# Moving the layernorm of the late slices from VectorE to GpSimd, and gathering a split into one place

### What is the reference?

```python
x = x + attn_a(layernorm(x))   # 16 heads; softmax(q k^T / 4) over the keys; see below
x = x + ffn(layernorm(x))
x = x + attn_b(layernorm(x))   # inside one block of 256 values per head
x = x + ffn(layernorm(x))

def attn_a(x):
    q, k, v = split(x @ w_in.T + b_in)
    att = softmax(einsum('blhd,bmhd->blmh', q, k) * scale, axis=2)
    opt = einsum('blmh,blhd->blhd', att, v)   # v is that of the row itself
    return opt @ w_out.T + b_out

def ffn(x):      # square(relu(x W_fc^T)) W_proj^T, then five spiking steps, spikes counted / 5
    ...
```

### What does the change do?

VectorE's `slice_norm` (two operations of 128x256 for each slice) goes; GpSimd's `slice_rstd` becomes `slice_norm` and does them too. GpSimd's call moves from the middle of the iteration to its end. `first_part` and `other_parts`, which stood before the FFN normalisation and at the end of the iteration, become `step_split`, one stretch behind the FFN normalisation. On VectorE the statistics of the next slice move from chunks 14 and 16 to chunks 17 and 19.

```diff
--- before.py
+++ after.py
@@ -982,15 +982,6 @@
                     stand_alone(dve, (s_stats, SLS * u + s + 1))
                     v.bn_aggr(s_mv[:, s, :], s_stat[:, s, :]).then_inc(s_aggr, 1)
 
-            def slice_norm(u):
-                dve.wait_ge(s_rstd, 2 * u + 2)
-                need(dve, s_tr, u)
-                dve.wait_ge(s_aggr, SLS * u + SLS)
-                for s in range(SLS):
-                    last = v.tensor_scalar(s_n[:, s, :], s_x[:, u % 2, s, :], s_mv[:, s, 0:1], s_rs[:, s:s + 1],
-                                           ALU.subtract, ALU.mult)
-                last.then_inc(s_xn, 1)
-
             stats(0)
             norm(0)
             stats(1)
@@ -1006,7 +997,6 @@
                 split(j)
             slice_stats(0)
             slice_aggr(0)
-            slice_norm(0)
 
             def ffn_stats_of(n, par, done, count):
                 dve.wait_ge(done, count)
@@ -1113,12 +1103,10 @@
                     if i3 is not None:
                         out_stats(i3, r3, c)
                     if u is not None and u + 1 < NSL:
-                        if c == 14:
+                        if c == 17:
                             slice_stats(u + 1)
-                        if c == 16:
+                        if c == 19:
                             slice_aggr(u + 1)
-                        if c == 25:
-                            slice_norm(u + 1)
             iterations(dve, phase_a)
 
 
@@ -1403,14 +1391,20 @@
             for g in range(NE):
                 group_rstd(g)
 
-            def slice_rstd(u):
+            def slice_norm(u):
 
                 stand_alone(pool, (s_aggr, SLS * u + SLS))
                 g_.tensor_scalar(s_var, s_mv[:, :, 1], EPS, 0.0, ALU.add, ALU.add).then_inc(s_rstd, 1)
                 pool.wait_ge(s_rstd, 2 * u + 1)
                 g_.tensor_tensor(s_rs, s_var, power[:, 0:SLS], ALU.pow).then_inc(s_rstd, 1)
 
-            def first_part(w):
+                stand_alone(pool, (s_rstd, 2 * u + 2), (s_tr, u))
+                for s in range(SLS):
+                    last = g_.tensor_scalar(s_n[:, s, :], s_x[:, u % 2, s, :], s_mv[:, s, 0:1], s_rs[:, s:s + 1],
+                                            ALU.subtract, ALU.mult)
+                last.then_inc(s_xn, 1)
+
+            def step_split(w):
 
                 if w < NE - 1:
                     stand_alone(pool, (g_qd, 2 * w + 2), (s_stored, steps_stored(w)))
@@ -1419,13 +1413,11 @@
                 g_.tensor_scalar(s_parts[:, 0, :, :], s_f, 1.0, 0.0, ALU.mult, ALU.add).then_inc(s_split, 1)
                 pool.wait_ge(s_split, 4 * w + 1)
                 g_.tensor_tensor(s_res, s_f, s_parts[:, 0, :, :], ALU.subtract).then_inc(s_split, 1)
-
-            def other_parts(w):
                 stand_alone(pool, (s_split, 4 * w + 2))
                 g_.tensor_scalar(s_parts[:, 1, :, :], s_res, 1.0, 0.0, ALU.mult, ALU.add).then_inc(s_split, 1)
                 pool.wait_ge(s_split, 4 * w + 3)
                 g_.tensor_tensor(s_parts[:, 2, :, :], s_res, s_parts[:, 1, :, :], ALU.subtract).then_inc(s_split, 1)
-            slice_rstd(0)
+            slice_norm(0)
 
             def normalise(n, which, got, step, dst, src, free, count):
 
@@ -1564,10 +1556,10 @@
                     normalise(i3, 1, qkv_mv, qkv_step, xn2, xout[:, 1 - par, :], qkv_tr, i3).then_inc(qkv_xn, 1)
                 if i2 is not None:
                     spikes(i2, i2, par, 2, 3)
-                if w is not None:
-                    first_part(w)
                 if i1 is not None:
                     normalise(i1, 0, ffn_mv, ffn_step, xn[:, :], xin[:, 1 - par, :], ffn_tr, i1).then_inc(ffn_xn, 1)
+                if w is not None:
+                    step_split(w)
                 if i2 is not None:
                     spikes(i2, i2, par, 4, 5)
                 if head0(it):
@@ -1576,8 +1568,6 @@
                     weigh_q(0, 0, 0)
                 if i3 is not None:
                     split_kv(i3)
-                if u is not None and u + 1 < NSL:
-                    slice_rstd(u + 1)
                 if i1 is not None:
                     square(i1, 0)
                 if i2 is not None:
@@ -1588,8 +1578,8 @@
                     spikes(i2, i2, par, 8, LIF_OPS)
                     need(pool, qkv_xn, i2 - 1)
                     result(i2, i2, par, x2_stored[par], 8 * (i2 - par))
-                if w is not None:
-                    other_parts(w)
+                if u is not None and u + 1 < NSL:
+                    slice_norm(u + 1)
                 if head0(it):
                     half_distance(0, 0, 1)
             iterations(pool, phase_a)
```

### What does the profiler show before the change?

The page is one execution under the profiler, slowest core; times in us unless marked ns, Lnnn a source line. Parts: engine busy times, 40 slices in busy tenths (PEclk is TensorE's granted clock), DMA queues, the critical chain, the costliest instruction groups (busy, mean ns, idle before and its releaser), DMA issues. The chain is left out here.

```text
span 2835.2 us, 42632 instructions
## 1 busy us (share of the span) xinstructions
PE 2390.1 (84%) x11933; PEld 1006.4 (35%) x12160; DVE 2526.4 (89%) x2606; ACT 2555.3 (90%) x4721; POOL 1281.6 (45%) x1897
## 2 busy tenths in 40 slices
PE   5788888878778777777888999999999899999995
PEld 2244444434334433443332233333233233233333
DVE  5799999999999999999979999999989899999991
ACT  2899999999999999999979999999999899999991
POOL 0146666555445544555432244344344344344445
PEclk8799999999999999999899999999999999999998
DMA  6521222332211111111111111111011111011010
GB/s 200 123 62 51 67 63 58 80 78 70 64 43 40 31 34 43 34 36 34 54 30 53 29 43 39 32 45 42 27 46 42 28 45 43 27 46 42 27 31 11
DMA packets 190983, 141.25 MB, mean 50 GB/s; under 512 B 92163, under 2 KB 177669, under 8 KB 190726
## 3 DMA queue, kind: packets, MB, share of 16 engines
q1 hardware_dynamic: 190726, 138.28, 18.4%
HBM read 92.04 MB, written 41.94 MB: 47 GB/s over the span
## 5 line engine op out<-in xcount | busy, mean ns | idle before, releaser
L1062 DVE TENSOR_REDUCE nmax<-score 128x1 f32<-128x1024 f32 x1024 | 1217.3, 1217 | 106.4 <-PE score L796 87.7
L1089 DVE TENSOR_REDUCE nmax<-score 128x1 f32<-128x1024 f32 x1024 | 1199.0, 1215 | 107.1 <-PE score L858 99.9
L1292 ACT ACTIVATE big<-score,nmax 128x1024 f32<-128x1024 f32 x1024 | 1138.6, 1118 | 106.0 <-DVE nmax L1062 91.9
L1335 ACT ACTIVATE score<-score,nmax 128x1024 f32<-128x1024 f32 x1024 | 1119.3, 1099 | 50.6 <-DVE nmax L1089 48.9
L858 PE MATMUL score<-big,shared 128*128 128x512 bf16 x1956 | 628.7, 403 | 265.0 <-ACT score L1335 227.8
L796 PE MATMUL score<-shared 128*128 128x512 bf16 x1913 | 584.9, 385 | 109.3 <-ACT big L1292 83.2
L777 PE MATMUL bank_g<-big,qw 128*32 128x512 f32 x4096 | 546.7, 607 | 4.1 <-POOL qw L1506 3.1
L796 PEld LDWEIGHTS score<-shared 128*128 128x128 bf16 x2048 | 136.0, 97 | 663.1 <-ACT big L1292 544.6
L858 PEld LDWEIGHTS score<-big,shared 128*128 128x128 bf16 x2048 | 131.1, 99 | 567.9 <-ACT score L1335 485.8
L1464 POOL TENSOR_SCALAR spk<-y 128x256 f32<-128x256 f32 x244 | 261.7, 1073 | 24.0 <-POOL cnt L1466 14.4
L1335 ACT ACTIVATION_READ_ACCUMULATOR score<-score,nmax 128x1 f32 x1024 | 220.6, 215 | 0.0
(11 more groups left out here) (155 smaller groups left out, 2133.9 us busy)
## 6 DMA issues: line engine op xcount, KB each, us to landing
shared<-q_parts SPq DMA_DIRECT2D x256, 64.0 KB, 2.4
shared<-kb_parts SPq DMA_DIRECT2D x256, 64.0 KB, 2.3
shared<-vb_parts SPq DMA_DIRECT2D x256, 64.0 KB, 2.3
big<-k_parts SPq DMA_DIRECT2D x48, 192.0 KB, 5.1
big<-k_parts SPq DMA_DIRECT2D x24, 256.0 KB, 7.9
kb_parts<-pieces SPq DMA_DIRECT2D x96, 64.0 KB, 1.6
vb_parts<-pieces SPq DMA_DIRECT2D x96, 64.0 KB, 1.6
shared<-in_x SPq DMA_DIRECT2D x32, 128.0 KB, 2.3
```

Of the source, the lines that this page charges most:

```text
L1062: v.tensor_reduce(nmax[:, par, c // NCH, c % NCH:c % NCH + 1], score_b(turn, c)[:, :], AX.X, ALU.max, negate=True).then_inc(max_b, 1)
L1089: v.tensor_reduce(nmax[:, par, c // NCH, c % NCH:c % NCH + 1], score_a(turn, c)[:, :], AX.X, ALU.max, negate=True).then_inc(max_a, 1)
L1292: a.activation(expo[:, c // NCH, (c % NCH) * CH:(c % NCH + 1) * CH], score_b(turn, c)[:, :], ACT.Exp, bias=nmax[:, par, c // NCH, c % NCH: ...
L1335: a.activation(s[:, :], s[:, :], ACT.Exp, bias=nmax[:, par, c // NCH, c % NCH:c % NCH + 1], accum_out=esum[:, par, c // NCH, c % NCH:c % N ...
```

### How fast was the old version?

| what | value |
|---|---|
| median of 3 runs | 2836.84 us (2831.59 to 2837.07) |
| profiled execution, its own time | 2837.07 us |
| its span in the trace | 2835.2 us |
| PE busy | 2390.1 us (84%) |
| VectorE (DVE) busy | 2526.4 us (89%) |
| ScalarE (ACT) busy | 2555.3 us (90%) |
| GpSimd (POOL) busy | 1281.6 us (45%) |
| mean granted TensorE clock | 0.97 of full speed |

### What was expected?

ScalarE was taken to bound iterations 3 to 9 of phase A, PE running a little ahead. About 1.8 us a slice over seven slices gave 12.6 us: 2836.8 + 12.6, about 2849 us, 8 in 10 between 2838 and 2860.

### Did it help?

The kernel now needs 0.76% more time.

The kernel after takes 2855.22 us (median of 4 runs, 2854.15 to 2857.28) against 2834.8 us before (4 runs), 20.4 us more. The ratio over a larger set of runs, 21 of them of the kernel after, is 1.0076, 95% interval 1.0062 to 1.0089; the two medians alone divide to 1.0072. The span of its trace is 2852.8 us, the mean granted clock 0.968.

The account below looks back on a forecast made before the run.

Parts of the forecast that it names:

- ScalarE bounds the stretch: Iterations 3 to 9 of phase A: ScalarE nearly full, waiting for a maximum only 7.8 us in 294 us.
- little of the VectorE time saved reaches the end: Two normalisations a slice leave VectorE, 1.7 us a slice, about 12 us over seven; VectorE is not the fuller engine.
- GpSimd delivers the slice at about 377.4 where PE wants it at 374.9: End of GpSimd's iteration: last addition about 373.5, then 1.1 + 2.5 us and small gaps; PE stops 2.5 us.
- PE's lead leaves 1.8 us a slice on the path: Before the next score: PE's 2.5 us stop, less some 0.7 us lead over ScalarE; seven slices give 12.6 us.
- The later squares cost a fraction more: Squares behind the joined split on GpSimd: they may cost a fraction more, with no figure in the sum.
- The other side: GpSimd finishes before PE's lead is used up, ScalarE's 7.8 us of waits shrink, about 2830 us; faster by over 0.2%: 0.08.

### Why the prediction had the direction right and the handoff too small

The main cause: PE, which takes its work in order, waits about 2.9 us in each of iterations 4 to 10 for the slice that GpSimd now normalises as the last work of the iteration before, and its clock falls from 2.4 to 1.2 GHz in each wait or within 1 us behind it. With nothing changed in the finished kernel but that normalisation placed ahead of the last spike counts, the wait was gone and the kernel took 2832.5 us in place of 2855.2 us.

- **ScalarE bounds the stretch and little of the VectorE time saved reaches the end.** In the kernel before the bound was right. Of the saving the outcome shows nothing, and the trace fits another reason that the prediction gave as well: GpSimd's chain from chunk 13 to the slice now sets the iteration's length, and time saved on VectorE at chunk 25 is spent waiting. Where the chain was shorter, with the split back in its two old places and the normalisation on GpSimd, the seven iterations took 7.4 us less than before, 1.1 us of about 1.7 us a slice. So "little" was wrong as a statement on VectorE's work.
- **GpSimd delivers the slice at about 377.4 where PE wants it at 374.9, a stop of 2.5 us.** Right in mechanism, and close. Counted from the start of the FFN normalisation, the slice was forecast 25.2 us later (352.20 to 377.4) and came 25.3 us later (357.81 to 383.14); the stop is 2.94 us.
- **PE's lead leaves 1.8 us a slice on the path, 12.6 us in all.** This is the step that was mis-sized. Removing the wait from the finished change, by the earlier normalisation, brought 23.5 us in seven iterations, 3.4 us each. Keeping PE busy with matmuls while it was held up brought 8.6 us of that, 1.2 us each: in the kernel after the granted clock fell from 1.00 to 0.50 at each wait, and the scores that VectorE waits for and the first projection ran at 1.2 GHz, in five of the seven iterations the four transposes too, in 1.11 us in place of 0.60 us. The prediction had no term for that. The wait itself is the other 2.1 us, near the 1.8 us forecast. The lead of 0.7 us that the forecast took off is shown in no row; a PE wait of 1.04 us, in the kernel with the split in its two old places, left ScalarE's waits at 0.7 us in 294 us, so there the lead was at least 1 us. The Trainium skill, "TensorE: Matmul & The Clock Gate", section "What's actually happening", says that the default state of TensorE's clock is the throttled one, 1.2 GHz, and that activity releases it to 2.4 GHz; the two levels in this trace, 0.50 and 1.00, agree.
- **The later squares cost a fraction more.** Right as far as it went, but not added to the sum: with the joined split alone, VectorE still normalising, the kernel took 2840.7 us against 2835.6 us, 0.7 us an iteration over seven.
- **The other side, GpSimd ready in time and a kernel of about 2830 us.** It did not happen in the change. With the normalisation earlier in GpSimd's order the slice was ready in time (2832.5 us); with the split in its two old places it came 1.04 us late, which cost nothing visible (2825.1 us). The order decides, not the engine.

The sum by iterations, each term the difference of two traces over the seven iterations, divided by seven: from the kernel before to the normalisation on GpSimd with the split in its two old places, the VectorE work gone, -1.1 us (298.7 - 306.1); from there to the joined split with the earlier normalisation, the late squares, +0.8 us (304.4 - 298.7); from there to the change with PE kept busy, the wait, +2.1 us (319.3 - 304.4); from there to the change itself, the clock, +1.2 us (327.9 - 319.3). It gives +3.1 us, or 21.8 us for the seven, beside 20.4 us by the medians. The terms hold in this order only, and each rests on one trace a kernel; the kernel with the split in its two old places kept a PE wait of 1.0 us, so the first two terms are less sure than the last two. The forecast set the first two at next to nothing. That -1.1 and +0.8 nearly cancel is luck, and it kept the forecast of 2849 us as close as it was.

### What carries over to other kernels?

Before moving work to an engine with idle time, follow that engine's chain from its last forced wait to the moment its result is needed by an engine that works in order: GpSimd was busy 45% of the span before, 64% of the stretch from 246 to 540 us, and still delivered 2.9 us late. Place the work with the nearest deadline first and the work that is awaited latest last. With the slice normalised ahead of the last spike counts the kernel took 2832.5 us in place of 2855.2 us; with the split in its two old places, its second half behind the slice's normalisation, it took 2825.1 us. When TensorE will idle at such a point, add what follows at the lower clock, read from stretches at either level.

### What did the runs show of the hardware?

VectorE's normalisation of a slice was slow beside GpSimd's work. In the prelude of the kernel before, with GpSimd idle, an operation of 128x256 took 408 to 412 ns; in the loop the same took 556 to 1131 ns. Cut to 8 columns it still took 277 to 1008 ns. The timelines of VectorE and GpSimd in the kernel with 8 columns:

```profile
...
362.28 1.20 DVE L991 TENSOR_SCALAR big<-big 128x8 f32<-128x8 f32 x2
...
```

```profile
...
362.23 1.04 POOL L1444 TENSOR_TENSOR hid<-hid 128x512 f32<-128x512 f32 x1 [2.58 <-ACT hid L1238]
...
```

The pair starts 0.05 us behind GpSimd's square of 1.04 us and the first of the two lasts about as long as the square. In the kernel before it was alike, against a square of 1.04 us from 366.91:

```profile
...
366.97 1.61 DVE L990 TENSOR_SCALAR big<-big 128x256 f32<-128x256 f32 x2
...
```

The Trainium skill, "SBUF — State Buffer", section "SBUF: two separate sides", says that the two engines share a pair of ports, which the instruction that starts first holds for its whole length while the other waits; of VectorE's operations it names those in a mode with two ports and those with two inputs in SBUF. The durations here fit, though no run took the square away to prove it. VectorE's statistics of the slice, which also read 128x256, took 407 to 420 ns in the same loop. If the durations above 410 ns are waiting, that was about half of the mean of 843 ns that one operation took in the loop of the kernel before. The 1.1 us a slice that came out without these two operations is more than the 0.82 us that they would take with GpSimd idle.
